# Mamba stage of a six-stage decoder: the second direction's rounding of C and the store of its rows placed later in the unit loop

## The diff under test

GpSimd's four steps of `split(1, ...)` stand at units 5, 7, 9 and 11 and no longer at 3, 5, 7 and 9, and with them the wait for `side_done` and the two waits on `bc_steps[1]`. SyncE stores the second direction's B rows at unit 9 and no longer at unit 5, and the wait for that store to land stands at unit 16, ahead of the first load of such a row, and no longer right behind the store. No instruction is added or taken away, and no operand is changed.

```diff
                 if s % NST == 0:
                     nc.gpsimd.wait_ge(dtu_later, s // NST)
-                if s in (8, 10):
-                    nc.gpsimd.wait_ge(bc_steps[1], s // 2 - 1)
+                if s in (10, 12):
+                    nc.gpsimd.wait_ge(bc_steps[1], s // 2 - 2)
...
             def side(s):
-                if s == 3:
+                if s == 5:
                     nc.gpsimd.wait_ge(side_done, 2)
-                if s in (3, 5, 7, 9):
-                    if s > 5:
+                if s in (5, 7, 9, 11):
+                    if s > 7:
                         nc.gpsimd.wait_ge(win_ready, s)
-                    split(1, (s - 3) // 2)
+                    split(1, (s - 5) // 2)
...
             def b_rows(d):
                 nc.sync.dma_start(a["b_rows"][d], X32[d][0:NST, :]).then_inc(rows_st, 16)
-                nc.sync.wait_ge(rows_st, 16 * d + 16)
             for s in range(UNITS1):
                 d, h, n = unit1(s)
                 if s == 0:
                     nc.sync.wait_ge(act_prep, ACT_MADE["x32"])
                     b_rows(0)
-                if s == 5:
+                    nc.sync.wait_ge(rows_st, 16)
+                if s == 9:
                     nc.sync.wait_ge(side_done, 2)
                     b_rows(1)
+                if s == NST:
+                    nc.sync.wait_ge(rows_st, 32)
```

## The computation

```python
def _selective_scan(u, dt, A, Bm, Cm, Dp, z):
    h0 = jnp.zeros((u.shape[0], u.shape[1], A.shape[1]), u.dtype)
    def step(h, inp):
        dt_l, u_l, B_l, C_l = inp
        h = jnp.exp(dt_l[..., None] * A) * h + (dt_l * u_l)[..., None] * B_l[:, None, :]
        return (h, jnp.einsum('bdn,bn->bd', h, C_l))
    ...
    return y * jax.nn.silu(z)

def _mamba_dir(xz, conv_w, conv_b, x_proj_w, dt_proj_w, dt_proj_b, A_log, Dp):
    x, z = jnp.split(xz, 2, axis=1)
    x = jax.nn.silu(_causal_conv(x, conv_w, conv_b))
    x_dbl = jnp.einsum('bdl,ed->bel', x, x_proj_w)      # rows: dt (8), B (16), C (16)
    ...
xz = jnp.einsum('bld,ed->bel', hidden_states, in_proj_w)
out_f = _mamba_dir(xz, ...)
out_b = _mamba_dir(xz[..., ::-1], ...)
y = out_f + out_b[..., ::-1]
return jnp.einsum('bdl,od->blo', y, out_proj_w)
```

## Baseline

| | |
|---|---|
| time before, median of 3 runs | 1052.45 us (1051.73 to 1053.25) |
| profiled execution, its own time | 1049.29 us |
| span of the profiled execution | 1047.4 us |
| TensorE busy in the span | 935.6 us (89%) |
| VectorE busy | 693.0 us (66%) |
| ScalarE busy | 590.9 us (56%) |
| GpSimd busy | 412.1 us (39%) |
| mean granted clock of TensorE | 0.947 |

### Profiler output for the unedited kernel

The page is one execution under the profiler, slowest core; times in us unless marked ns, Lnnn a source line. Parts: engine busy times, 40 slices in busy tenths (PEclk is TensorE's granted clock), DMA queues, the critical chain, the costliest instruction groups (busy, mean ns, idle before and its releaser), DMA issues.

```text
span 1047.4 us, 16359 instructions
## 1 busy us (share of the span) xinstructions
PE 935.6 (89%) x5516; PEld 557.2 (53%) x5558; DVE 693.0 (66%) x1083; ACT 590.9 (56%) x1165; POOL 412.1 (39%) x263
## 2 busy tenths in 40 slices
PE   6699989997789899899976988999999999998866
PEld 3345545553245444455543544777777777765444
DVE  3689888995967866687115544668668668753262
ACT  4467768773467666667935764443553453443254
POOL 3497666643101110110001110557767767665001
PEclk9879999997599999999999986899999999999899
DMA  2377677858589767697202001110100100100000
GB/s 68 111 251 258 215 256 233 307 186 153 106 171 138 89 107 113 108 130 88 47 30 67 2 1 57 57 29 29 57 28 28 56 28 0 29 1 0 1 1 16
DMA packets 47093, 95.65 MB, mean 91 GB/s; under 512 B 11233, under 2 KB 23425, under 8 KB 46898
## 3 DMA queue, kind: packets, MB, share of 16 engines
q1 hardware_dynamic: 41090, 71.78, 31.3%
q10 hardware_dynamic: 5936, 23.00, 6.1%
HBM read 78.01 MB, written 16.68 MB: 90 GB/s over the span
## 4 chain that ended last, share of the span: by engine, by line
PE 55%; DVE 6%; ACT 6%; issue 4%; SPq 2%; DMA 2%; POOL 2%; another core or an unknown queue 0%; POOLq 0%; ACTq 0%; DVEq 0%
PE ps L1460 10%; PE ps L1483 10%; PE ps L894 7%; PE ps L867 7%; PE ps L1427 4%; PE ps L836 4%; PE ps L927 3%; DVE arena L1012 2%; PE ps L1229 2%; SPq L1072 2%; ACT arena L1326 2%; PE ps L1440 1%; POOL arena L1572 1%; PE ps L1501 1%; DMA arena<-k_parts 1%
## 5 line engine op out<-in xcount | busy, mean ns | idle before, releaser
L1572 POOL TENSOR_TENSOR arena<-arena 128x800 f32<-128x800 f32 x96 | 185.1, 1928 | 113.1 <-ACT arena L1544 112.3
L953 ACT ACTIVATE arena<-ps 128x400 f32<-128x400 f32 (+1 forms) x384 | 168.1, 504 | 75.6 <-PE ps L894 72.8
L992 DVE TENSOR_REDUCE arena<-ps 128x1 f32<-128x512 f32 (+3 forms) x273 | 162.6, 653 | 55.0 <-remote 35.2
L1544 ACT ACTIVATE arena<-arena 128x400 f32<-128x400 f32 x192 | 101.2, 537 | 133.4 <-DVE arena L1606 133.1
L1606 DVE TENSOR_TENSOR arena<-ps,arena 128x400 f32<-128x400 f32 x192 | 106.5, 569 | 88.5 <-PE ps L1483 88.4
L1460 PE MATMUL ps<-arena 128*128 128x400 f32 (+1 forms) x384 | 150.6, 501 | 0.4 <-issue 0.4
L582 POOL TENSOR_TENSOR arena<-arena 128x800 f32<-128x800 f32 x63 | 118.6, 1899 | 44.0 <-DVE arena L690 26.8
L690 DVE TENSOR_TENSOR_SCAN arena<-ps,arena 128x400 f32<-128x400 f32 x128 | 119.6, 977 | 20.8 <-POOL arena L582 8.8
L894 PE MATMUL ps<-arena 97*128 97x200 bf16 (+1 forms) x768 | 118.0, 252 | 8.7 <-DMA arena<-k_parts 4.2
L836 PE MATMUL ps<-arena 128*128 128x512 bf16 (+3 forms) x278 | 110.5, 406 | 7.3 <-DVE arena L965 3.5
L313 PE MATMUL ps<-arena,weights_mamba 128*128 128x400 f32 x256 | 101.0, 518 | 0.0
(11 more groups left out here) (211 smaller groups left out, 1326.7 us busy)
## 6 DMA issues: line engine op xcount, KB each, us to landing
arena<-b_rows SPq DMA_DIRECT2D x64, 400.0 KB, 5.0
arena<-k_parts SPq DMA_DIRECT2D x56, 361.0 KB, 10.8
k_parts<-arena ACTq DMA_DIRECT2D x8, 1083.0 KB, 7.0
v_rows<-arena ACTq DMA_DIRECT2D x8, 816.0 KB, 10.8
arena<-v_rows SPq DMA_DIRECT2D x8, 816.0 KB, 20.7
ctxT<-ctx_t ACTq DMA_DIRECT2D x8, 722.0 KB, 9.4
ctxT<-ctx_t SPq DMA_DIRECT2D x8, 722.0 KB, 4.2
arena<-ctx SPq DMA_DIRECT2D x8, 704.0 KB
```

Of the source, the lines that this page charges most:

```text
L953: nc.scalar.activation(PT[kt % 2][0:n, g * HT:(g + 1) * HT], PS[0:n, QK_BANKS[g], 0:HT], ACT.Exp).then_inc(exp_done, 1)
L992: nc.vector.tensor_reduce(MX[0:m, t, c:c + 1], PS[0:m, max_bank(unit), 0:KC[c][1]], X_AXIS, ALU.max).then_inc(mx_read, 1)
L1572: nc.gpsimd.tensor_tensor(DS[0:n, :], PT5[kt % 2][0:n, :], (ZERO if kt == 0 else DS)[0:n, :], ALU.add).then_inc(ds5, 1)
```

## A guess before measuring

VectorE was taken to set the Mamba stage's pace. Unit 6's scan 7.4 us earlier, with later stages about 7 us earlier, less 0.3 us for small losses, gave 1045.3 us, range 1043.3 to 1049.3.

## Timing with the edit

Faster: a run takes 0.78% less time than it did.

The changed kernel takes 1046.66 us (median of 20 executions, 1042.77 to 1054.23), the kernel before, beside it, 1054.76 us (median of 20, 1050.20 to 1065.08). The ratio is 0.9922 with a 95% interval of 0.9899 to 0.9944: 8.1 us less by the medians, and by the interval some 6 to 11 us less. The profiled execution took 1045.04 us (1049.29 before), with a span of 1043.2 us (1047.4) and a mean granted clock of 0.946 (0.947).

The account below looks back on a forecast made before the run.

Parts of the forecast that it names:

- Three waits of 5.02, 2.14 and 0.74 us: Mamba stage, units 3 to 6: VectorE waits 7.90 us in all for GpSimd; without them unit 6's scan starts 7.4 us earlier.
- 44.2, 47.2 and 50.1 us: Mamba stage: expected starts of scans 4, 5 and 6 after the change, scan 5 behind TensorE's broadcast of C.
- The row of unit 9: SyncE's load list: this B row, loaded right behind the moved store, lands ahead of its use; no size given.
- 0.3 us of small losses: Taken off the gain for one unit where TensorE or ScalarE comes last, and for the granted clock falling elsewhere.
- the other three rounding steps: GpSimd in the Mamba stage: the three steps after the first fall where GpSimd runs ahead; no cost given.
- the strongest way to a loss: TensorE stays longer in its low clock, up to 2.5 us a unit; three such units give 1052.9 us; no separate chance.
- The later stages start about 7 us earlier: After the Mamba stage: everything to its end hangs on units, so the gain of about 7 us carries over.

## Looking back

### Why the prediction was right, and where it missed

The kernel went from 1054.76 to 1046.66 us, a ratio of 0.9922 (0.9899 to 0.9944). The forecast took 7.1 us off (from a time before of 1052.45 us, median of 3 runs), and 8.1 us were measured, 6 to 11 by the interval; the 1.0 us between the two is not resolved. The main cause: in the Mamba stage VectorE's scans of units 4 to 6 no longer wait for GpSimd. The copies of the second direction's X32 (the projection that holds its B and C rows) come at about 46 us into the span of the kernel before, and both engines that feed the scans had a wait for them in their lists: GpSimd at unit 3, SyncE at unit 5, ahead of the load of unit 5's B row. With both moved behind the work of units 4 and 5, the way from unit 3's scan to unit 6's shrank from 16.87 to 9.42 us. Counted from the first product with C, that of unit 8 comes at 24.04 and 24.03 us in two traces of the changed kernel, and at 32.30 and 31.10 us in two of the kernel before. Counted from the first scan, the first layer norm comes at 202.9 and 203.1 against 212.7 and 209.5, a gain of 6.4 to 9.8 us, and the 8.1 us lie in that range.

**Three waits of 5.02, 2.14 and 0.74 us go, and unit 6 comes 7.4 us earlier: right.** The prediction read three waits of VectorE for GpSimd and put the scan of unit 6 7.4 us earlier without them. It came 7.45 us earlier (from 24.31 to 16.86 us after the first scan). The scans were foretold at 44.2, 47.2 and 50.1 us; less the 2.18 us by which the first scan started later they came at 44.24, 47.27 and 50.11. The row of unit 9, loaded behind the store, was not waited for, as foretold.

**The two moved parts are in series, and neither is worth much alone: the prediction named both waits and did not say this, the runs do.** With GpSimd's rounding moved alone the scan of unit 4 came 4.94 us earlier, but unit 5 still stood behind its B row, and the ratio was 1.0023 (0.9989 to 1.0056). With the store and its wait moved alone unit 4 stayed where it was, unit 5 came 1.7 to 2.1 us earlier, and the ratio was 0.9994 (0.9958 to 1.0029). The 5.02 us that the profile puts down to GpSimd were thus no measure of what GpSimd's part would give. What counts most in SyncE's part is the wait for X32 at the head of the load list, not the wait for the store's landing: with the landing's wait at unit 16 but the store at unit 5, unit 8 came at 32.32 us, no earlier than before. Unit 5's row was issued 1.4 us earlier there, which its slower way (5.5 us and not 4.0, beside two loads of ScalarE) took back; so the landing's wait had a cost too, of some 1.4 us in the issue.

**ScalarE's loads for the next stage, which the prediction left out, count once units move.** ScalarE loads the next stage's weights and first context at unit 4, and the prediction gave that no term. With the rounding moved alone ScalarE got to unit 4 earlier, so its loads of 451.5 and 722 KB were issued 1.6 and 1.3 us ahead of unit 5's row and no longer 3 us behind it. The row was ready 6.4 us after its issue where it took 4.0, and unit 8 came 2.5 to 3.7 us later than in the kernel before. With those two loads put off to unit 6 the row took 3.9 us again and unit 8 came at 32.23 us. So these loads are shown as the cause of that kernel's loss, by one trace of each. The Trainium skill, "DMA: Bandwidth & Descriptors", section "Queues, rings and completion order", says that each DMA engine takes turns between the queue rows that it has work for, packet by packet. The traces fit this: in the 8 us around that row the two queues held 42.8% and 42.4% of the engines. In the whole change these two loads come just as early (48.81 and 49.17 us), but the rows of units 5 to 8 have been issued by then, and no scan waits for a row in units 4 to 8.

**The prediction took off 0.3 us of small losses, for a unit where TensorE or ScalarE comes last and for the clock: mis-sized, in both directions.** It held that the other three rounding steps fall where GpSimd runs ahead. For the last one that isn't so: the step at unit 11 costs 0.43 us at unit 12 (3.27 us from product to product, 2.84 before) in both traces of the changed kernel, and 0.36 to 0.42 us in the other three runs that moved the rounding. The clock gave instead of taking. In the kernel before TensorE sits idle 4.58 us at unit 4 and comes back at half rate; its adding to y then takes 2.62 to 2.87 us and not 1.50, and in one of its two traces it holds up unit 6 by 0.7 us (3.55 us from product to product, 2.84 in the other). In the changed kernel that gap is gone, and the granted clock stays 1.00 from 48 to 68 us, against 0.50 from 56 to 64 us before. So what the prediction named as the strongest way to a loss, that TensorE would stay in its low clock for longer, went the other way round. Its price for that, up to 2.5 us a unit, is borne out by no run: the most that a unit lost to TensorE at half rate is 1.4 us (4.21 us from product to product at unit 6, in both kernels that moved the rounding and left the store). There, too, the gap came first: TensorE sat idle for 6.9 to 9.4 us behind the late row of unit 5. What this is worth varies: in the two traces of the kernel before the clock came back behind a different unit (three additions to y at the low rate in one, one in the other), and unit 8 stood 1.2 us apart, 0.8 us of it by the clock. The Trainium skill, "TensorE: Matmul & The Clock Gate", under "What's actually happening", says that the gate lets half the pulses of 2.4 GHz through once the array has been idle and that the moment of the return differs between runs of one kernel; these two traces agree.

**The later stages start about 7 us earlier: right, as far as the traces can tell.** The first layer norm comes 7.6 us earlier by the span of the first two traces, and 6.4 to 9.8 us earlier from the first scan. The span as a whole was only 4.2 us shorter. What it lacks lies where traces differ without an order by kernel: the time up to the first scan was 33.25 and 36.13 us in two traces of the kernel before and 35.43 and 35.78 in two of the changed one, the cross attention took 293.7 to 301.4 us over eight traces, and from the second layer norm to the end it was 502.5 to 507.6 us. That the gain is kept to the end is thus not seen in single spans; it rests on the medians of 20. A loss of 1.6 us at unit 30 came in two traces of eight, one of them the first of the kernel before, so that the 9.8 us hold it and the 6.4 us do not; ScalarE's decay was late there by a wait that the profile does not name, and what it waits for stays open.

### What to carry to other kernels

When a late result is waited for in the lists of two engines that feed the same consumer, move both waits behind the work that doesn't need it; the wait that the profile names longest is only the first of the series, and moving it alone gave no gain that the runs resolve here (1.0023, 0.9989 to 1.0056), where both gave 0.9922. A DMA's place in its issuing engine's list is a wait for everything ahead of it: look at what stands at the head of a load queue, and at what the other queue will issue once its engine runs earlier. Where executions of one kernel differ by 10 us, count a stage's marks from its own start, and trace both kernels twice: at unit 8 the changed kernel repeated within 0.01 us and the kernel before only within 1.2 us. A gap can also cost more than its own length: behind one of 6.9 us TensorE came back at half rate, and one unit behind it lost another 1.4 us.

### What the runs showed of the hardware that was not expected

Two loads of 1.17 MB together in ScalarE's queue, issued 1.3 to 1.6 us ahead of a 400 KB row in SyncE's queue, put off the row by 2.5 us (6.4 against 3.9 us until it could be used). With them issued about 0.2 us ahead of and behind the row it was 5.5 us, in one trace. An earlier issue, by 1.4 us, was thus worth nothing where it brought the row into the company of two large loads.
